# Two PSUM banks for the gate product and one for the transposed rows in the expert blocks of a macaron network

### What is the reference?

```python
# E, TOPK, H, I = 8, 2, 256, 512
logits = 30 * tanh((x @ w_gate) / 30)
probs = softmax(logits)
_, idx = top_k(probs, 2)
weights = probs * one_hot(idx, 8).sum(-2)
for e in range(8):
    h = silu(x @ w1[e]) * (x @ w3[e])
    out = out + h @ w2[e] * weights[:, e:e + 1]
...
x = x + 0.5 * _L0_ffn_ref(_layernorm(x), ...)      # f1
x = x + _L0_attn_ref(_layernorm(x), ...)
x = x + 0.5 * _L0_ffn_ref(_layernorm(x), ...)      # f3
x = x + 0.5 * _L1_ffn_ref(...); x = x + _L1_attn_ref(...); x = x + 0.5 * _L1_ffn_ref(...)
```

### Which lines change?

The gate product of block b goes to bank b % 2 of two, and so waits for the SiLU of block b-1 where it waited for that of block b. The transposed rows have one bank instead of two, so X of block b waits for VectorE's copy of block b-1 instead of b-2. The number of banks stays eight. The order of instructions stays as it was on every engine, ScalarE's included. The product that ranks the tokens before the blocks uses the first bank of G.

```diff
-        psG, psU = m.ps("G"), m.ps("U")
-        psH, psX, psO = ([m.ps(f"{n}{j}") for j in range(2)] for n in "HXO")
-        psR, psTab = psG, psU
+        psU, psX = m.ps("U"), m.ps("X")
+        psG, psH, psO = ([m.ps(f"{n}{j}") for j in range(2)] for n in "GHO")
+        psR, psTab = psG[0], psU
...
             def turn_x(b):
                 pe.wait_ge(s_in[b % RING], 16 * (b // RING + 1))
-                if b >= 2:
-                    pe.wait_ge(s_xT, b - 1)
+                if b:
+                    pe.wait_ge(s_xT, b)
                 for k in range(KD):
-                    last = nc.tensor.transpose(psX[b % 2][:, k * P:(k + 1) * P],
+                    last = nc.tensor.transpose(psX[:, k * P:(k + 1) * P],
...
                 pe.wait_ge(s_xT, b + 1)
-                if b:
-                    pe.wait_ge(s_silu, b)
-                up(b, e, self.wg, psG, s_g)
+                if b >= 2:
+                    pe.wait_ge(s_silu, b - 1)
+                up(b, e, self.wg, psG[b % 2], s_g)
...
-                nc.scalar.activation(sg[b % 2][:, :], psG[:, :], ACT.Silu).then_inc(s_silu, 1)
+                nc.scalar.activation(sg[b % 2][:, :], psG[b % 2][:, :], ACT.Silu).then_inc(s_silu, 1)
...
-                nc.vector.tensor_copy(xT[b % 2][:, :, :], psX[b % 2][:, 0:D].rearrange("p (k t) -> p k t", t=P))\
+                nc.vector.tensor_copy(xT[b % 2][:, :, :], psX[:, 0:D].rearrange("p (k t) -> p k t", t=P))\
```

### What does the profiler show before the change?

The page is one execution under the profiler, slowest core; times in us unless marked ns, Lnnn a source line. Parts: engine busy times, 40 slices in busy tenths (PEclk is TensorE's granted clock), DMA queues, the critical chain, the costliest instruction groups (busy, mean ns, idle before and its releaser), DMA issues. The chain is left out here.

```text
span 3386.6 us, 46518 instructions
## 1 busy us (share of the span) xinstructions
PE 2919.2 (86%) x14488; PEld 2042.4 (60%) x14488; DVE 2082.8 (62%) x3606; ACT 1305.7 (39%) x2866; POOL 1493.9 (44%) x1589
## 2 busy tenths in 40 slices
PE   4888369999999999858865999997988886799998
PEld 2444147777777777634443788885444443588887
DVE  4222569888889788732226555555788785555554
ACT  2111224444445444411112222223788886222222
POOL 3222438867777677512222212112677775212120
PEclk7999669888989888779997999998999998899999
DMA  5111200000000000231112111000000000201000
GB/s 208 34 36 33 66 12 13 13 2 13 13 2 13 13 12 1 86 110 34 35 46 61 29 28 28 0 1 15 1 1 0 0 0 8 56 15 28 14 0 25
DMA packets 112898, 93.63 MB, mean 28 GB/s; under 512 B 58467, under 2 KB 99949, under 8 KB 112690
## 3 DMA queue, kind: packets, MB, share of 16 engines
q1 hardware_dynamic: 100978, 68.26, 6.7%
q0 software_dynamic: 7488, 18.63, 1.7%
q10 hardware_dynamic: 4224, 4.19, 0.3%
HBM read 76.37 MB, written 16.52 MB: 27 GB/s over the span
## 5 line engine op out<-in xcount | busy, mean ns | idle before, releaser
L1365 POOL TENSOR_TENSOR atm_probs_lo<-atm_probs,atm_probs_hi 128x512 fp32r<-128x512 f32 x256 | 331.5, 1312 | 113.6 <-ACT atm_probs_hi L1485 112.4
L529 ACT ACTIVATE f_e_h_hi<-f_e_h 128x512 fp32r<-128x512 f32 x192 | 121.5, 633 | 528.4 <-DVE f_e_h L621 528.4
L491 POOL TENSOR_TENSOR f_e_g_hi<-f_e_raw_g,zero 128x768 fp32r<-128x768 f32 x16 | 23.9, 1493 | 629.7 <-PE f6x_O L76 268.6
L1983 POOL TENSOR_TENSOR ssmm_mix<-ssmm_decay,ssmm_cb 128x512 f32<-128x512 f32 x128 | 182.7, 1427 | 230.1 <-DVE ssmm_decay L2238 163.1
L628 DVE TENSOR_TENSOR f_e_h_lo<-f_e_h,f_e_h_hi 128x512 fp32r<-128x512 f32 x192 | 158.9, 827 | 162.4 <-ACT f_e_h_hi L529 162.4
L2215 DVE SCALAR_TENSOR_TENSOR ssmm_conv<-ssmm_padded,ssm_conv_w_x,ssmm_conv 128x512 f32<-128x512 f32 x198 | 217.6, 1099 | 64.3 <-ACT ssmm_conv L2151 61.8
L1531 DVE TENSOR_REDUCE atm_row_max<-atm_S 128x1 f32<-128x512 f32 x256 | 171.0, 674 | 42.1 <-PE atm_S L1406 42.0
L1484 ACT ACTIVATE atm_probs<-atm_T 128x512 f32<-128x512 f32 x256 | 153.1, 598 | 81.9 <-PE atm_T L1425 81.0
L2089 PEld LDWEIGHTS ssmm_ps_y<-ssmm_xdt,ssmm_mix 128*128 128x128 f32 x1024 | 143.4, 216 | 35.7 <-issue 34.4
L2089 PE MATMUL ssmm_ps_y<-ssmm_xdt,ssmm_mix 128*128 128x64 f32 x1024 | 162.8, 310 | 0.0
L2238 DVE TENSOR_TENSOR_SCAN ssmm_decay<-ssmm_ps_decay,ssm_delta 128x512 f32<-128x512 f32 x128 | 155.1, 1212 | 1.8 <-PE ssmm_ps_decay L2047 1.6
(11 more groups left out here) (686 smaller groups left out, 9436.4 us busy)
## 6 DMA issues: line engine op xcount, KB each, us to landing
f_w_g<-in_L_ffn_w_dram SPq DMA_DIRECT2D x16, 512.0 KB, 10.3
f_w_u<-in_L_ffn_w_dram SPq DMA_DIRECT2D x16, 512.0 KB, 10.2
f_w_d<-in_L_ffn_w_dram SPq DMA_DIRECT2D x16, 512.0 KB, 10.9
f_e_raw_g<-in_L_ffn_wg_dram SPq DMA_DIRECT2D x32, 192.0 KB, 2.7
f_e_raw_u<-in_L_ffn_wu_dram SPq DMA_DIRECT2D x32, 192.0 KB, 3.7
f_e_raw_d<-in_L_ffn_wd_dram SPq DMA_DIRECT2D x16, 384.0 KB, 4.5
f1m_back<-f_y_rows SPq DMA_DIRECT2D x8, 512.0 KB, 4.8
f3m_back<-f_y_rows SPq DMA_DIRECT2D x8, 512.0 KB, 4.7
```

The source lines that it names most:

```text
L1365: nc.gpsimd.tensor_tensor(pr[j][1][:, :], pT[j][:, :], pr[j][0][:, :], ALU.subtract)\
L1983: nc.gpsimd.tensor_tensor(mt[j][:, :, :], lt[j][:, :, :], cb[j][:, :].unsqueeze(1).to_broadcast([P, HG, P]), ALU.mult)\
```

### What were the times without the change?

| | before |
|---|---|
| Time of the profiled execution | 3388.36 us |
| Span of the profile | 3386.6 us |
| PE busy over the span | 2919.2 us (86%) |
| DVE busy | 2082.8 us (62%) |
| ACT busy | 1305.7 us (39%) |
| POOL busy | 1493.9 us (44%) |
| PE, ACT, DVE busy in 1500 to 1600 us (blocks of f3) | 84.75, 16.80, 21.58 us of 100 |
| Granted TensorE clock from 80 to 340 us (blocks of f1) and from 1500 to 1760 us (f3) | 1.00 |
| Granted clock from 60 to 80 us and from 1470 to 1500 us (starts of the blocks) | 0.64, 0.77 |

### What was expected?

TensorE was taken to set the pace in the blocks of f1 and f3, except for a 1.15 us wait per block. A gain of 0.95 to 1.05 us times 74, 70 to 78 us, led to 3330 us, range 3305 to 3348.

### What happened to the run time?

The changed kernel took 3290.15 us as the median of four runs (3278.01 to 3320.88), the kernel before 3396.16 us over four (3382.2 to 3402.35). A ratio in this document is that of the means of the runs, and a run more than 1.5% above the fastest of the same kernel is left out of it. The profiled execution after took 3278.01 us over a span of 3276.3 us.

The account below looks back on a forecast made before the run.

Parts of the forecast that it names:

- the gain per block: In the blocks of f1 and f3: each shorter by 0.95 to 1.05 us, times 74, so 70 to 78 us.
- the scatter of the rest of the kernel: Outside the blocks of f1 and f3: the prediction gave no term for it.
- the dropped wait for the SiLU: Before the next block's gate in f1 and f3: 1.15 us, 37 times per stage, 85.6 us in all.
- the hand-over from VectorE to TensorE: From h's end at 307.17 us to H: 0.24 us, as after the SiLU, so H at 307.4 to 307.5.
- TensorE's own limit: In a steady block: gate starts when O ends, at 305.48 us, and TensorE alone reaches H at 307.30 us.
- the feared fall of the clock: In 78 blocks: TensorE without its pause granted 0.8 of full clock, about 121 us more, ending at about 3450 us.
- The single bank of the transposed rows: For X: no cost in steady blocks; one wait for a copy at each stage's start, under 1 us.
- GpSimd and the DMA: In the blocks of f1 and f3: both have slack; no size given.

### Why the direction was right and the size too small

The prediction was that two banks would let TensorE begin the gate of the next expert block without waiting for ScalarE's SiLU, that some of that wait would come back ahead of the transposes of the hidden rows, and that the kernel would go from 3401.93 to about 3330 us (3305 to 3348). It measured 3290.15 against 3396.16 us. Two terms of the sum failed: the gain per block was put too small, and the scatter of the rest of the kernel was put at nothing.

**The main cause is the dropped wait for the SiLU.** Before, TensorE stood 1.15 us ahead of the gate product in 37 blocks of each of the two expert stages. After the change a block takes 6.07 us where it took 7.24 us, and the two stages together are 83.6 us shorter. With the two banks kept and the old wait put back, the waits were 42.8 us in each stage again, the blocks took as long as before, and the kernel took 3393.22 us (3398.18 us for the kernel before beside it). So it is the wait and not the bank as such.

**The first step that failed is the hand-over from VectorE to TensorE.** It was right that the unchanged chain of O, copy of O, SiLU and h would now meet the transposes of h. The time at which they would start was mis-sized. It was put at 0.24 us after the end of h, which is the gap between the end of the SiLU and the start of the gate, a hand-over from ScalarE and to another instruction. Measured after the change it is 0.06 us (h ends at 283.36 us, the transposes start at 283.42). From the start of O to the transposes it is 3.64 us, so on the clock of the trace before they start at 303.59 + 3.64 = 307.23 us, where 307.4 to 307.5 was forecast and 308.45 was measured before. That is 1.22 us earlier. As the first weight load of the transposes is no longer hidden, the up product behind them gives 0.05 us back (0.49 us after their start instead of 0.44), and a block gains 1.17 us instead of 0.95 to 1.05: 83.6 us over both stages, where 71.9 us were taken off. The trace of before showed the hand-over in the last block of the stage, where no gate stands in between: h ends at 349.67 + 0.69 = 350.36 us and the transposes start at 350.42. These are the rows of before in question, three of a steady block and then three of the last (start, length, engine, instruction, idle time before it and what ended it):

```profile
308.89 1.88 PE L879 MATMUL f1m_U<-f_w_u,f1m_xTb 128*128 x4
...
310.61 0.38 PE L873 MATMUL f1m_X<-ident,f1m_xb 128*128 128x128 f32 x2
...
310.82 1.89 PE L907 MATMUL f1m_O<-f_w_d,f1m_hT 128*128 x8
...
346.79 1.89 PE L907 MATMUL f1m_O<-f_w_d,f1m_hT 128*128 x8
...
349.67 0.69 DVE L1049 TENSOR_TENSOR f1m_h<-f1m_U,f1m_silu 128x512 f32<-128x512 f32 x1 [3.98 <-ACT f1m_silu L935]
...
350.42 0.65 PE L898 MATMUL f1m_H<-ident,f1m_h 128*128 128x128 f32 x4 [1.74 <-DVE f1m_h L1049]
```

From O to the transposes the last block gives 3.63 us. With the further steps of the steady block, whose transposes of h start at 308.45 us (0.44, 1.72 and 0.22 us from there to the up product, the transposes of the rows and O), that makes 6.01 us, or 6.06 with the 0.05 us of the exposed load: the measured block within 0.01 us. The gap isn't one number for every hand-over from VectorE: at the start of the stage after the change, the second transposes of the rows start 0.16 us after the copy that they wait for (67.99 to 68.15 us).

**TensorE's own limit was also put too late.** The prediction had the gate start where the row of O ends, and TensorE reach the transposes 1.15 us earlier than before. The reading that failed is that O holds TensorE for the whole length of its row. With nothing to wait for, the gate starts 1.73 us after the start of O (279.78 to 281.51), though the row of O is 1.89 us long, and the transposes follow the gate by 1.72 us and not by the 1.82 us of before, since the gate's first weight load is hidden behind O (it starts at 281.30 us). The Trainium skill, in Perfetto Trace Analysis, section Tensor Engine Instruction (MATMUL, LD_WEIGHTS), says that the end of a matmul in the profile is estimated from its size and a delay of SBUF and not observed. The trace agrees in that a row's end is no bound for the next start: O's row ends at 281.67 us and the gate starts at 281.51. Whether the estimate or an overlap of the two products is behind these 0.16 us isn't shown. By the starts, TensorE alone can do a block in 1.73 + 1.72 + 0.44 + 1.72 + 0.22 = 5.83 us (from O to the gate, the transposes of h, the up product, the transposes of the rows and the next O), that is 1.41 us less than before, and the wait of 1.15 us in the profile is less than what it cost. With ScalarE's SiLU put ahead of its copy of O, h was done long before the transposes and a block took 5.82 us. The 0.25 us between that and 6.07 us is what the kept order of ScalarE leaves ahead of the transposes; the forecast had put 0.1 to 0.2 us there.

**The second step that failed is the scatter of the rest of the kernel, for which the forecast has no term.** From the forecast to the measured median it is 39.85 us. The blocks' part is 11.7 us, and with the measured gain of the blocks alone the kernel would have ended at 3401.93 - 83.6 = 3318 us, inside the range. The median of the kernel before, taken with one more run, is 5.8 us lower than the 3401.93 us that the forecast started from. The remaining 22.4 us match no part of the change: in the profiled execution the untouched state-space stage was 24.9 us shorter at a granted clock of 0.92 instead of 0.89. In six profiles of kernels with and without the change in front of it this stage took 895.8 to 934.1 us, and both extremes stood behind shortened blocks. The kernel before alone went from 3404.56 us at a mean clock of 0.906 to 3359.28 us at 0.921. In two runs at nearly equal clocks, 0.910 and 0.911, the kernel before took 3388.39 us and the changed one 3296.75 us; with 3.0 us for each 0.001 (the slope of those two runs of the kernel before) the change is worth about 89 us by estimate. With the first of the two expert stages changed alone this estimate gives 42 us (3339.99 us at 0.912), with the second alone 44 us (3341.52 us at 0.911). So the 22 us are scatter of the clock for the most part, which by chance fell on the same side as the larger gain in the blocks. Some 6 of the 89 us are an artefact of the estimate, as the 83.6 us that went were at the full clock and their absence lowers the mean by about 0.002. A systematic part of a few us stays open; why the clock scatters isn't shown.

**The rest held.** TensorE kept the full granted clock in the steady blocks (1.00 from 80 to 280 us), so the feared fall of the clock didn't come there. The single bank of the transposed rows cost one wait at the start of each stage: in the first the second transposes started at 68.15 us instead of 67.93, and the first gate at 69.2 us instead of 69.0. GpSimd and the DMA set no pace in the steady blocks, where TensorE was busy for 198.62 of 200 us.

### What carries over to other kernels?

When a wait goes, work out the new time of the loop from start to start along each chain, and take each hand-over from a row with the same two instructions; the first or last turn of the loop often shows, already in the trace before, the case without the removed piece. The idle time in brackets is no upper bound for the gain, as a matmul that waits also loses what it would have had without the wait: here 0.16 us by which it starts ahead of the end of the row before it, and 0.10 us of a hidden weight load, so that 1.15 us of idle time cost TensorE's own loop 1.41 us. And put the scatter of untouched stages into the range: here one such stage alone moved by up to 38 us from kernel to kernel, and a kernel with nothing changed by 45 us between two runs. Where each run has its mean granted clock beside it, compare runs at equal clocks.

### What did the runs show of the hardware that wasn't expected?

In both stages of the changed kernel the granted clock fell to one half (1.2 of 2.4 GHz) during the last O, about half a microsecond after its start, when TensorE had waited for the chain in the last block. Windows of 5, 5 and 2 us after the change, with the columns of the stretches further up (length, busy us of PE, PEld, DVE, ACT and POOL, the granted clock, DMA share, GB/s), then the last O of f1 after and before:

```profile
300.00:305.00 5.00, 4.97 (x18) 2.68 (x17) 1.12 (x2) 1.17 (x3) 0.99 (x1) 1.00 0.03 6
305.00:310.00 5.00, 2.60 (x12) 1.80 (x11) 1.12 (x2) 1.25 (x3) 0.98 (x1) 0.93 0.01 0
310.00:312.00 2.00, 1.97 (x5) 1.01 (x3) 0.00 (x0) 0.00 (x0) 0.00 (x0) 0.50 0.00 0
```

```profile
308.77 3.20 PE L907 MATMUL f1m_O<-f_w_d,f1m_hT 128*128 x8 [0.65 <-ACT f1m_hT L939]
```

```profile
351.73 1.97 PE L907 MATMUL f1m_O<-f_w_d,f1m_hT 128*128 x8 [0.66 <-ACT f1m_hT L939]
```

The last O of f1 took 3.20 us there, against 1.97 us before, and that of f3 3.30 us: 1.2 to 1.3 us per stage. It was the same in f1 when f1 was changed alone (2.96 us). In f3 changed alone the clock was still 1.00 at that place and the last O took 1.97 us. In all six stages that kept the old wait it took 1.96 or 1.97 us, though TensorE waited as long in their last block (1.74 and 0.66 us in f1 before). So the fall came in three of four stages with the dropped wait and the old order of ScalarE, and in none with the old wait; what decides it isn't shown.
